# Attention maxima taken twelve tiles ahead in place of fourteen, with two ring turns exchanged

**Trace summary.** The page is one execution under the profiler, slowest core; times in us unless marked ns, Lnnn a source line. Parts: engine busy times, 40 slices in busy tenths (PEclk is TensorE's granted clock), DMA queues, the critical chain, the costliest instruction groups (busy, mean ns, idle before and its releaser), DMA issues. The chain is left out here.

```text
span 873.1 us, 32049 instructions
## 1 busy us (share of the span) xinstructions
PE 787.0 (90%) x11834; PEld 480.5 (55%) x11834; DVE 712.1 (82%) x1013; ACT 629.0 (72%) x1143; POOL 290.2 (33%) x437
## 2 busy tenths in 40 slices
PE   4999839999999999999999999999989628999994
PEld 1678803444444444444444444444468625999994
DVE  5976767999999999999999989999527665888883
ACT  3676605888888888888888888888955524666662
POOL 5630000013343333302233233421114403587762
PEclk9999958999999999999999999999989757999998
DMA  6356973444555545445454544544043504555640
GB/s 178 82 140 189 361 227 98 104 126 137 138 145 138 131 133 140 116 118 143 117 136 134 146 137 134 153 124 109 4 164 119 173 29 74 116 127 126 145 109 14
DMA packets 89802, 114.21 MB, mean 131 GB/s; under 512 B 40267, under 2 KB 56809, under 8 KB 88210
## 3 DMA queue, kind: packets, MB, share of 16 engines
q1 hardware_dynamic: 79248, 80.35, 34.0%
q0 software_dynamic: 9184, 26.16, 11.2%
q10 hardware_dynamic: 1314, 6.95, 2.1%
HBM read 77.23 MB, written 33.19 MB: 126 GB/s over the span
## 5 line engine op out<-in xcount | busy, mean ns | idle before, releaser
L921 DVE TENSOR_REDUCE neg_max<-max_ps 128x1 f16<-128x1024 f32 x384 | 452.2, 1221 | 39.3 <-PE max_ps L762 32.3
L904 ACT ACTIVATE probs<-ring_ps 128x512 f32<-128x512 f32 x768 | 413.7, 596 | 67.8 <-PE ring_ps L796 58.4
L796 PE MATMUL ring_ps<-q_side,k_side 113*32 113x512 f16 x3072 | 239.2, 383 | 7.9 <-DMA q_side<-rel_split 4.3
L808 PE MATMUL out_ps<-probs,values 128*32 128x256 f32 x3072 | 199.4, 379 | 0.2 <-ACT probs L904 0.2
L762 PE MATMUL max_ps<-k_side,q_side 48*128 48x256 f16 x1536 | 136.8, 278 | 15.9 <-ACT ident L879 9.3
L808 PEld LDWEIGHTS out_ps<-probs,values 128*32 128x32 f32 x3072 | 92.2, 110 | 70.5 <-ACT probs L904 0.7
L658 POOL COPY max_copies<-neg_max 128x32 f16<-128x32 f16 x48 | 10.2, 212 | 348.1 <-DVE neg_max L921 348.1
L796 PEld LDWEIGHTS ring_ps<-q_side,k_side 113*32 113x32 f16 x3072 | 73.2, 94 | 92.8 <-ACT probs L904 39.2
L762 PEld LDWEIGHTS max_ps<-k_side,q_side 48*128 48x128 f16 x1536 | 49.0, 95 | 120.0 <-issue 69.5
L1493 PE MATMUL hid_ps<-slot_t,w_top 128*118 128x128 f16 x312 | 68.5, 219 | 2.4 <-DMA slot_t<-slot_rows 2.2
L1497 PE MATMUL hid_ps<-slot_t,w_tail 128*118 128x128 f16 x312 | 68.3, 219 | 0.0
(11 more groups left out here) (238 smaller groups left out, 1336.3 us busy)
## 6 DMA issues: line engine op xcount, KB each, us to landing
q_side<-rel_split SPq DMA_DIRECT2D x384, 64.0 KB, 2.3
q_side<-qk_split SPq DMA_DIRECT2D x192, 64.0 KB, 2.5
rel_split<-expert_weights ACTq DMA_DIRECT2D x6, 1024.0 KB, 4.9
rel_split<-expert_weights SPq DMA_DIRECT2D x6, 1024.0 KB, 6.0
q_side<-qk_split SPq DMA_DIRECT2D x48, 128.0 KB, 2.8
k_side<-qk_split SPq DMA_DIRECT2D x144, 32.0 KB, 1.8
token_rows<-tn_parts SPq DMA_DIRECT2D x8, 512.0 KB, 3.3
expert_weights<-in_w_t POOLq DMA_DIRECT2D x32, 117.2 KB, 3.0
```

What stands on the lines that cost most here:

```text
L796: last = nc.tensor.matmul(ring_ps[turn_of(k) % BANKS][at:at + COLS, :], k_side[slot(s)][:, tile * P + at:tile * P + at + COLS], queries, s ...
L808: last = nc.tensor.matmul(out_ps[quarter * 2 * HD:(quarter + 1) * 2 * HD, :], values[j][:, tile, :], probs[:, u % 2 * GROUP + 2 * i + quar ...
L904: nc.scalar.activation(probs[:, u % 2 * GROUP + i, :], ring_ps[turn_of(k) % BANKS][:], ACT.Exp).then_inc(exp_done, 1)
L921: nc.vector.tensor_reduce(neg_max[:, j % 2, t:t + 1], max_ps[t % 2][:], AX, ALU.max, negate=True).then_inc(tile_max, 1)
```

**Starting point.**

- median of 3 runs: 874.74 us (871.36 to 875.2)
- span of the profiled execution: 873.1 us
- TensorE busy (matmul): 787.0 us, 90%
- VectorE busy: 712.1 us, 82%
- ScalarE busy: 629.0 us, 72%
- VectorE, maxima (L921), 384: 452.2 us
- ScalarE, exponentials (L904), 768: 413.7 us

**Task.**

```python
qkv = xf @ qkv_w.T + qkv_b
rel_h = jnp.einsum('bhwc,hkc->bhwk', r_q, Rh)
rel_w = jnp.einsum('bhwc,wkc->bhwk', r_q, Rw)
bias = (rel_h[:, :, :, :, None] + rel_w[:, :, :, None, :]).reshape(b * heads, n, n)
attn = jax.nn.softmax(jnp.einsum('bnd,bmd->bnm', q * scale, k) + bias, axis=-1)
out = jnp.einsum('bnm,bmd->bnd', attn, v)
```

**Modification.** Four of the next head's maxima, in place of six, are done when a step begins. Units 0 and 1 take its last four, and units 2 and 3 the first four of head n+2. The turned maxima take turn 13 of the ring, at the end of unit 2, and the turned output takes turn 8, at the end of unit 1; VectorE normalises after unit 1. The wait for the operands of head n+2 moves from unit 1 to unit 2. Ahead of step 0, four tiles of head 1 are taken in place of six.

```diff
--- before.py
+++ after.py
@@ -560,7 +560,8 @@
     GROUP = 4
     RING = 2 * GROUP
     BANKS = 3
-    MAX_AT, TURNED_AT, TURN = 8, 13, 2 * KT + 2
+    MAX_AT, TURNED_AT, TURN = 13, 8, 2 * KT + 2
+    AHEAD = KT // 2
     HIGH = HD + 2 * HS
     COLS = 2 * HD
     with ExitStack() as ctx:
@@ -600,8 +601,9 @@
 
         def turn_of(k):
 
-            at = k + (k >= MAX_AT)
-            return at + (at >= TURNED_AT)
+            first, second = sorted((MAX_AT, TURNED_AT))
+            at = k + (k >= first)
+            return at + (at >= second)
 
         def slot(s, ahead=0):
 
@@ -827,7 +829,7 @@
                 for _ in range(times):
                     nc.tensor.matmul(ring_ps[0][:], k_side[0][:, 0:P], k_side[0][:, 0:HALF], start=True, stop=True)
 
-            for n, tiles in ((0, KT), (1, 6)):
+            for n, tiles in ((0, KT), (1, AHEAD)):
                 pe.wait_ge(loaded[n], 16 * LOADS)
                 for t in range(tiles):
                     raw_scores(n, n, t, KT * n + t >= 2)
@@ -841,16 +843,16 @@
                     if u == 0:
 
                         pe.wait_ge(max_loaded[slot(s)], 16 * (head(s) + 1))
-                    if u == 1 and s.after(2):
+                    if u == 2 and s.after(2):
                         pe.wait_ge(loaded[slot(s, 2)], 16 * LOADS * (head(s, 2) + 1))
                     scores(s, u, 0)
                     scores(s, u, 1)
                     for i in range(2):
 
-                        if u == 0 and s.after(1):
-                            raw_scores(s.n + 1, slot(s, 1), 6 + i, True)
-                        if u >= 1 and s.after(2):
-                            raw_scores(s.n + 2, slot(s, 2), 2 * (u - 1) + i, True)
+                        if u < 2 and s.after(1):
+                            raw_scores(s.n + 1, slot(s, 1), AHEAD + 2 * u + i, True)
+                        if u >= 2 and s.after(2):
+                            raw_scores(s.n + 2, slot(s, 2), 2 * (u - 2) + i, True)
                     scores(s, u, 2)
                     scores(s, u, 3)
                     if u == 0 and s.before(1):
@@ -862,12 +864,12 @@
                             pe.wait_ge(out_copied, s.n)
                     if u >= 1:
                         weighted_values(s.n, slot(s), u - 1)
-                    if u == 1 and s.after(1):
+                    if u == 1 and s.before(1):
+                        bank_free(s, TURNED_AT)
+                        turn_out(s.n - 1)
+                    if u == 2 and s.after(1):
                         bank_free(s, MAX_AT)
                         transpose_max(s.n + 1, slot(s, 1))
-                    if u == 2 and s.before(1):
-                        bank_free(s, TURNED_AT)
-                        turn_out(s.n - 1)
 
             steps(pe, BH, SLOTS, step)
             weighted_values(BH - 1, (BH - 1) % SLOTS, PAIR_TILES - 1)
@@ -904,7 +906,7 @@
                         nc.scalar.activation(probs[:, u % 2 * GROUP + i, :], ring_ps[turn_of(k) % BANKS][:], ACT.Exp).then_inc(exp_done, 1)
                         if u == 0 and i == 3 and s.before(1):
                             copy_out(s.n - 1, s.before(2))
-                        if k + 1 == MAX_AT and s.after(1):
+                        if turn_of(k) + 1 == MAX_AT and s.after(1):
 
                             copy_max(s.n + 1, slot(s, 1), head(s, -1) + 1 if s.before(1) else None)
 
@@ -935,18 +937,18 @@
                 by = recip[:].rearrange("p (q b o) -> p q b o", b=2, o=1).broadcast_to([P, QUARTERS, 2, HD])
                 nc.vector.tensor_tensor(dst, by_tile[:, :, :, 0:HD], by, ALU.mult).then_inc(att_done, 1)
 
-            for n, tiles in ((0, KT), (1, 6)):
+            for n, tiles in ((0, KT), (1, AHEAD)):
                 for t in range(tiles):
                     take_max(n, n, t, False)
 
             def step(s):
                 for u in range(PAIR_TILES):
                     for i in range(2):
-                        if u == 0 and s.after(1):
-                            take_max(s.n + 1, slot(s, 1), 6 + i, False)
-                        if u >= 1 and s.after(2):
-                            take_max(s.n + 2, slot(s, 2), 2 * (u - 1) + i, u == 1 and i == 0)
-                    if u == 2 and s.before(1):
+                        if u < 2 and s.after(1):
+                            take_max(s.n + 1, slot(s, 1), AHEAD + 2 * u + i, False)
+                        if u >= 2 and s.after(2):
+                            take_max(s.n + 2, slot(s, 2), 2 * (u - 2) + i, u == 2 and i == 0)
+                    if u == 1 and s.before(1):
                         normalize(s.n - 1, head(s, -1), slot(s, -1), s.before(2))
 
             steps(dve, BH, SLOTS, step)
```

**After the run.**

| | before | after |
|---|---|---|
| median | 874.97 us (871.36 to 876.18) | 888.95 us (888.71 to 891.82) |
| span of the profiled execution | 873.1 us | 889.7 us |
| VectorE, maxima: busy / idle before | 452.2 / 39.3 us | 452.5 / 57.8 us |
| ScalarE, exponentials: busy / idle before | 413.7 / 67.8 us | 415.6 / 82.4 us |

A forecast was written before the change was run, and what follows sets the result against it. TensorE, VectorE and ScalarE feed one another in attention steps of about 10.45 us, none with much spare time. 874.7 us plus 4.6 of waits minus 2.8 at the start gave about 876.5 us, range 869 to 887.

The forecast's parts named there:

- The transfer loses its slack: Attention steps: the maxima's transfer, issued 4.7 us before the next head's first scores, would land within 0.2 us of the need.
- A wait of 0 to 0.3 us in each of 46 steps, likeliest 0.1: 4.6 us: Next head's first scores, waiting for the maxima's transfer: 0 to 14 us in all, likeliest 4.6 us.
- The normalisation would delay the copy by 0.1 to 0.4 us, and the exchange of turns is even: Unit 2: normalising the turned output holds a ring bank, delaying the maxima's copy 0.1 to 0.4 us; exchanging turns itself costs nothing.
- The wait for operands moves together with the transfers it waits for: Attention steps: the operand wait and the transfers it waits for both move later; no time was added for it.
- The gain at the start, net 2.8 us after what goes back in step 46: Before step 0: two fewer tiles of head 1 gain up to 3.9 us; lower clock and step 46 return some.

**Why the prediction was wrong.**

The forecast was 876.5 us, 869 to 887, with no change and slower nearly even; the kernel takes 888.95 us, 1.018 times the time before. The main cause: the change leaves the transfer of the maxima, which SyncE issues, no slack, and it lands late in about every third step, behind loads of expert weights that GpSimd issues just ahead of it. TensorE waits 15.2 us for it in 15 steps, 14 of them with such a load, where it waited nothing before. With those loads (the experts' first two weight matrices) cut to 8 of 469 columns the changed kernel took 872.43 us, 1.0003 times the kernel before; with them issued earlier in the step it took 878.86 us, 1.0078 times. (The kernel before had a median of 870.55 us beside both.)

- *The transfer loses its slack.* Right. It had 4.7 us between issue and need and was forecast to land within 0.2 us of the need (the forecast's own times, a landing at 619.9 to 620.0 and a need at 620.22, give 0.2 to 0.3). In an undisturbed step of the changed kernel it was issued at 405.64, landed after 1.8 us, and the scores began at 407.57.
- *A wait of 0 to 0.3 us in each of 46 steps, likeliest 0.1: 4.6 us.* This is the step that failed. The sum used the median landing, 1.8 to 1.9 us, while the row it was read from also had a maximum of 3.6 us. With no slack the late landings count, not the median. In both kernels the transfer lands late in about two steps of five: 2.3 us or more in 20 of 47 transfers before and in 18 after. Most steps waited nothing, 15 waited 1.0 us on average, up to 2.2. The forecast had no row on what else moves beside the transfer. The time that the steps lost is 21.3 us, or 4.6 times the forecast term, and above the 14 us that it allowed at most.
- *The normalisation would delay the copy by 0.1 to 0.4 us, and the exchange of turns is even.* The second half held in what the traces show: undisturbed steps take 10.3 to 10.4 us before and after. Of the first half little is seen: the forecast's times without any delay give 2.1 us from the issue to the scores, and undisturbed steps have 1.9 to 2.1, so the delay is at most 0.2 us, and no wait came of it.
- *The wait for operands moves together with the transfers it waits for.* Right, and more depends on it than the forecast said. With the turns exchanged but six tiles kept ahead, the kernel took 1001.13 us, 1.147 times the kernel before, with 85.1 us of waits for position rows, since SyncE issues them behind the transfer of the maxima. In the changed kernel these waits are 5.7 us against 4.3.
- *The gain at the start, net 2.8 us after what goes back in step 46.* Right: the first output copy comes 3.3 us earlier (148.06 against 151.40), and the stretch between the 46th and the 47th copy is 0.5 us longer (9.79 against 9.30).

The account closes so, in the profiled executions: 3.3 us gained at the start, 21.3 us lost in the steps, 1.3 us less behind the attention, 16.6 us more in all. The 1.3 us says nothing of the change, since that last stretch varies from 225.1 to 232.4 us among the profiled executions of all runs. Of the 21.3 us, the recorded waits for the maxima are 15.2 and the added ones for position rows 1.4. Another 0.5 is the longer step 46. The remaining 4 us or so are not assigned wait by wait; part of them is TensorE's lower clock after the two longest waits, told below.

Not all of the loss is from these loads. Cutting them in the kernel before also gained, 0.8% (0.9921), so the change still costs 0.8% without them. In the trace of the changed kernel with the loads cut, most of the time still lost in the steps is in four steps that wait for late maxima or late position rows. What holds those up stays open, since no run took the remaining traffic away.

The Trainium skill, "DMA: Bandwidth & Descriptors", section on queues, rings and completion order, states that each transfer engine takes turns among the queues that have work for it, a whole packet at a time. By that rule a small transfer on SyncE's queue has to share the transfer engines with GpSimd's loads. The traces agree as far as they go: the transfer of 8 KB lands after 2.3 to 3.6 us in 16 of 17 steps with a load just ahead of it, against 1.8 us in an undisturbed one, and after 1.8 to 2.2 us in 16 of those 17 with the loads' bytes cut. The taking of turns itself, and at which point of its way the transfer is held up, no run here shows.

**What to carry to other kernels.**

When a change moves a small transfer close to its deadline, price it with the spread of its landings, step by step, and not with the median: slack of 2.9 us hid 20 late landings of 47 here, and no wait came of them until it was gone. Look at what else is issued around it, on other queues too, and move that bulk traffic, or leave the transfer the slack. And list what stands behind it in the same issuing queue, since all of it becomes late with it.

**What the runs showed of the hardware.**

- Two loads in a row held up a later small transfer more than either alone. In the changed kernel, with the load of an expert's third weight matrix (384 KB) issued 1.8 to 2.0 us ahead of the transfer and no other load in front of it, the transfer landed after 1.8 to 2.0 us in five steps. With another weight load 3.4 to 3.5 us ahead as well, when those loads were issued earlier, the same five steps (8, 13, 18, 28, 33) gave 4.4, 3.4, 3.1, 3.0 and 2.4 us. A weight load alone 3.3 to 4.0 us ahead left 1.8 to 2.3 us. One step is against the first half: in step 3 the third matrix's load alone went with 4.3 us, and with 3.3 to 3.6 us in three further profiles (the changed kernel again, with the loads early, and with the loads cut). The profile has 0.02 MB of instructions moved about then, and no run separates the two.
- Behind the longest waits the clock fell as well. In the changed kernel, TensorE stood 2.2 us for the latest landing, 4.3 us after issue. A little later its granted clock fell to 0.50, which is 1.2 GHz, for some 3 us, and came back. The same happened behind the second longest wait, of 1.6 us, from 443.5 on. Windows after (us; busy us of each engine with its instructions; then PEclk, DMA share, GB/s):

```profile
176.00:178.00 2.00, 0.78 (x16) 0.20 (x8) 1.39 (x2) 0.84 (x2) 0.00 (x0) 1.00 0.27 73
178.00:181.00 3.00, 2.01 (x32) 1.08 (x36) 1.03 (x1) 1.55 (x3) 0.00 (x0) 0.95 0.52 135
181.00:184.00 3.00, 3.00 (x31) 0.96 (x20) 1.60 (x3) 2.02 (x5) 0.00 (x0) 0.50 0.40 105
184.00:186.00 2.00, 2.00 (x50) 1.09 (x48) 2.00 (x2) 1.09 (x2) 0.00 (x0) 0.98 0.41 103
```

That step took 13.59 us, 3.25 over an undisturbed one, for a wait of 2.2. The Trainium skill, "TensorE: Matmul & The Clock Gate", section on the clock gate, states that the lower clock is the default and that activity releases it. The trace agrees: the clock fell behind the idle time and came back while TensorE was busy throughout.
